# A selective scan in state order: the spread B made by transposes, the linear product moved into its bank

## The chip, the cores and the metric

The kernel runs on all 8 cores of one Trainium2 chip as one program. Each core has five engines that are used here: TensorE (PE), VectorE (DVE), ScalarE (ACT), GpSimd (POOL) and SyncE (SP), which only starts transfers. The metric is the device time of the slowest core in microseconds. The cores don't talk to each other.

## The reference

A sequence is normalised, goes through a state space layer with a gate, and beside that through a linear layer with a quantised weight and a low-rank part. Both are added to the input.

```
xn   = layernorm(x)                                   # x: 4 x 1024 x 256
xc   = silu(causal_conv4(xn) + conv_b)
dt   = softplus(xc @ Wd.T + bd);  Bm = xc @ Wb.T;  Cm = xc @ Wc.T    # 16 states
h    = exp(A * dt) * h + dt * xc * Bm                  # scan over time, A = -exp(log_a)
y    = sum over the 16 states of h * Cm
gate = sigmoid(xn @ Wg.T + bg)
ssm  = (y * gate) @ Wo.T + bo
w    = int4(kernel) * scale                            # round and clip
ffn  = xn @ w + bias + (xn @ a) @ b
out  = x + ssm + ffn
```

## The kernel before, in words

A core has one half of one sequence, 512 tokens (four tiles of 128) and 256 channels (two halves of 128 partitions). It also computes what it needs of the 512 tokens before, called the prefix, since the state at the start of its half (`h0`) hangs on them; for even cores the prefix counts as zero (`prefix_counts`). Everything is written by hand: the order of the code of each engine is the order of its queue, and semaphores join the engines.

The head goes once through both parts: statistics, transposes of the normalised tokens (`transposes`), convolution (half 0 on TensorE as products with diagonal taps, half 1 on VectorE), silu, the products for dt (`project_delta`), softplus, a running sum of the prefix deltas (`prefix_steps`) and `u` = dt * xc (`main_u`). TensorE runs 27 products on zeros ahead of that (`keep_busy`). Beside it GpSimd and VectorE quantise the weight into `Wff` (`quantise`). The B values of the prefix are split into three bf16 parts (`b_parts`), and B and C of the main part go to `bc_tok`.

Then come the 16 states, each in these steps:

- ScalarE makes the exponentials of state n (`state_exps`), three states ahead (`LEAD`), for prefix and main in one instruction per half.
- GpSimd multiplies the prefix part by u (`times_u`) and the main u by B (`times_b`, into `ub_tok`), of which ScalarE does one tile in three states of four (`times_b_last`).
- TensorE spreads B of state n over all partitions (`fill_b`, into `b_ps`, bank 0): one bf16 product of `b_parts` with `pick`. It transposes `ub_tok` by halves into a ring of three banks (`turn_ub`).
- VectorE multiplies the prefix part by the spread B and sums it into `h0` (`start_state`, line 614), then scans both halves (`scan`, line 641).
- TensorE transposes the states (`turn_states`), ScalarE scales them by C (`times_c`), and TensorE sums them over the states into two banks by transposes (`sum_states`), one state behind.

The gate's products stand in iterations 0 and 1 (`project_gate`). State 15 is scanned in two halves of tokens; VectorE scales it, adds state 14 to it, and one sum takes both. The linear products xn @ `Wff` (`linear`) go straight into the banks of the output tiles, the last of them between the last transposes and the last sums; the products with Wo are added on top. GpSimd prepares `xb` = x + biases, VectorE adds it at the end, and three transfers store the four tiles.

What sets the order on TensorE in iteration n, before: second half of `turn_ub(n+1)`, `fill_b(n+1)`, `sum_states(n-1)`, `turn_states(n)`, first half of `turn_ub(n+2)`. On ScalarE: `times_c(n-1)`, the tile of `times_b_last(n+3)`, `state_exps(n+3)`. Each engine takes its queue strictly in that order.

## Time and profile before

| what | value |
|---|---|
| median of the runs | 120.88 us (fastest 120.77) |
| the profiled execution | 121.47 us |
| its slowest core | core 7, span 119.9 us |
| spans of the cores | 115.6 to 119.9 us |
| busy on core 7 | PE 100.9, DVE 93.3, ACT 78.9, POOL 76.9 us |

A span is the time from a core's first instruction to its last; the profiled execution's own time is larger by what lies around it. A busy engine isn't always a bound: three engines are above nine tenths busy through most of the states, so the waits in the timelines tell more than the sums. All times in the rows are microseconds from the start of the core's span.

### The profile page before, as it was taken

To read this page: it belongs to the slowest core of one execution; us is meant where nothing else is said; L and a number is where in the kernel's file an instruction comes from. 1 tells how busy PE (TensorE), PEld (TensorE's weight loads), DVE (VectorE), ACT (ScalarE), POOL (GpSimd) and SP (SyncE) were. 2 spreads that over 40 slices of the span, in tenths; PEclk is the share of its full clock that TensorE was granted. 3 is DMA by queue.
4 is the path that set the end of the run, shared out by engine and by line. 5 is a ranking of instruction groups with operands and counts; after the bars stand their busy time and mean duration, and the time that the engine had idled before them with its cause. 6 is when DMAs were issued, how large, how long until landed. Compare 5 with 4: busy or idle time off the path is not lost.

```text
span 119.9 us, 2237 instructions; the slowest of 8 cores (115.6 to 119.9 us)
## 1 busy us (share of the span) xinstructions
PE 100.9 (84%) x541; PEld 68.4 (57%) x541; DVE 93.3 (78%) x168; ACT 78.9 (66%) x134; POOL 76.9 (64%) x102
## 2 busy tenths in 40 slices
PE   4993999999908969996988989889887977799891
PEld 1342446434208856454767757677567865687680
DVE  0068764897998097968399999999999999998541
ACT  0047526149466199199999999999999999531000
POOL 2017427821808059949999999999999999930000
PEclk9999599999995555799999999999999999999999
DMA  1898400000000000000000000000000000000005
GB/s 27 220 265 207 128 4 3 0 0 5 3 0 3 0 0 0 0 0 0 5 0 3 0 0 0 5 0 3 0 0 5 3 0 0 0 5 0 0 0 175
DMA packets 3819, 3.21 MB, mean 27 GB/s; under 512 B 976, under 2 KB 3664, under 8 KB 3808
## 3 DMA queue, kind: packets, MB, share of 16 engines
q1 hardware_dynamic: 2656, 2.26, 6.8%
q10 hardware_dynamic: 1152, 0.81, 2.6%
q8 instruction: 5, 0.08, 0.3%
q14 instruction: 6, 0.05, 0.2%
HBM read 2.55 MB, written 0.52 MB: 26 GB/s over the span
## 4 chain that ended last, share of the span: by engine, by line
PE 45%; issue 17%; DVE 16%; ACT 13%; DMA 5%; DVEq 1%; ACTq 1%
DVE hist L641 11%; PE banks L772 7%; PE banks L787 6%; PE banks L828 6%; ACT exps L453 5%; ACT hc_tok L463 5%; DMA cols_sb<-cols 5%; PE banks L875 5%; PE banks L861 4%; PE banks L943 3%; PE banks L850 3%; PE banks L837 2%; PE banks L759 2%; DVE exps L614 2%; PE banks L813 2%
## 5 line engine op out<-in xcount | busy, mean ns | idle before, releaser
L361 POOL TENSOR_TENSOR exps<-exps,u 128x1024 f32<-128x1024 f32 (+1 forms) x18 | 38.1, 2124 | 7.0 <-ACT exps L453 7.0
L641 DVE TENSOR_TENSOR_SCAN hist<-exps,h,banks 128x512 f32<-128x512 f32 (+1 forms) x32 | 38.1, 1233 | 0.1
L453 ACT ACTIVATE exps<-steps,a_col 128x1024 f32<-128x1024 f32 x32 | 36.8, 1259 | 0.0
L463 ACT ACTIVATE hc_tok<-banks,bc_tok 128x256 f32<-128x256 f32 x60 | 25.3, 601 | 3.6 <-PE banks L861 3.6
L614 DVE SCALAR_TENSOR_TENSOR exps<-exps,prefix_counts_sb,banks 128x512 f32<-128x512 f32 x32 | 22.7, 746 | 5.5 <-PE banks L802 4.3
L828 PE MATMUL banks<-ident_sb,ub_tok 128*128 128x128 f32 x128 | 20.5, 294 | 6.4 <-DVE hist L641 5.2
L372 POOL TENSOR_SCALAR ub_tok<-u_tok,bc_tok 128x256 f32<-128x256 f32 x48 | 22.1, 477 | 3.3 <-DVE bc_tok L715 3.3
L828 PEld LDWEIGHTS banks<-ident_sb,ub_tok 128*128 128x128 f32 x128 | 15.6, 151 | 9.6 <-issue 9.6
L875 PE MATMUL banks<-ident_sb,hc_tok 128*128 128x128 f32 x120 | 17.7, 280 | 1.6 <-ACT gate_t L477 0.8
L861 PE MATMUL banks<-ident_sb,hist 128*128 128x128 f32 x128 | 17.1, 273 | 0.2 <-DVE hist L641 0.2
L875 PEld LDWEIGHTS banks<-ident_sb,hc_tok 128*128 128x128 f32 x120 | 12.8, 141 | 7.3 <-issue 7.0
L861 PEld LDWEIGHTS banks<-ident_sb,hist 128*128 128x128 f32 x128 | 14.4, 141 | 1.5 <-issue 1.4
L884 PE MATMUL banks<-warm 128*128 128x512 bf16 x27 | 7.6, 448 | 1.7 <-POOL warm L309 1.7
L772 PE MATMUL banks<-xn,taps 128*128 128x512 f32 x16 | 8.4, 665 | 0.2 <-issue 0.2
L787 PE MATMUL banks<-xc,WdT 128*128 128x512 f32 x16 | 7.5, 601 | 0.3 <-issue 0.2
L471 ACT ACTIVATE ub_tok<-u_tok,bc_tok 128x256 f32<-128x256 f32 x12 | 7.6, 630 | 0.0
L541 DVE BATCH_NORM_STATS2 stats<-x_tok 128x6 f32<-128x256 f32 x8 | 2.8, 410 | 6.1 <-DMA x_tok<-x 6.1
L802 PE MATMUL banks<-b_parts,pick_sb 48*128 48x512 bf16 x16 | 6.6, 414 | 0.0
L406 ACT ACT_TABLE_LOAD x1 | 1.3, 1283 | 7.7 <-DMA cols_sb<-cols 7.7
L884 PEld LDWEIGHTS banks<-warm 128*128 128x128 bf16 x27 | 2.9, 111 | 5.9 <-issue 3.9
L378 POOL TENSOR_TENSOR u<-prefix_delta,xc 128x512 f32<-128x512 f32 x2 | 3.1, 1588 | 4.7 <-ACT prefix_delta L440 4.7
L772 PEld LDWEIGHTS banks<-xn,taps 128*128 128x128 f32 x16 | 3.3, 221 | 4.0 <-issue 4.0
(104 smaller groups left out, 112.3 us busy)
## 6 DMA issues: line engine op xcount, KB each, us to landing
x_tok<-x ACTq DMA_DIRECT2D x2, 256.0 KB, 7.3
x_tok<-x SPq DMA_DIRECT2D x2, 256.0 KB, 6.0
WdT<-wd_t SPq DMA_DIRECT2D x1, 256.0 KB, 10.8
kern_sb<-kern ACTq DMA_DIRECT2D x1, 256.0 KB, 10.9
bias_sb<-bias SPq DMA_DIRECT2D x1, 256.0 KB, 7.8
WgT<-wg_t SPq DMA_DIRECT2D x1, 256.0 KB, 8.0
WoT<-wo_t SPq DMA_DIRECT2D x1, 256.0 KB, 8.2
out<-xn_tok SPq DMA_DIRECT2D x1, 256.0 KB, 2.2
```

What stands on the lines that cost most here:

```text
L361: nc.gpsimd.tensor_tensor(eu, eu, u[:, PREFIX, halves], ALU.mult).then_inc(eu_ready, halves.stop - halves.start)
L372: ins = nc.gpsimd.tensor_scalar(ub_tok_slot(n)[:, tt], u_tok[:, tt], bc_tok[:, tt, n:n + 1], 0.0, ALU.mult, ALU.add)
L453: nc.scalar.activation(exps[:, n % EXPS, h].rearrange("p c t -> p (c t)"), steps[:, h].rearrange("p c t -> p (c t)"), ACT.Exp, scale=a_col ...
L463: ins = nc.scalar.activation(hc_tok[:, n % 2, tt], hT_ps[:, tt], ACT.Identity, scale=bc_tok[:, tt, STATE + n:STATE + n + 1])
L614: nc.vector.scalar_tensor_tensor(out=eu, in0=eu, scalar=prefix_counts[:], in1=b_ps, op0=ALU.mult, op1=ALU.mult, accum_out=h0[:, n, h:h + 1 ...
L641: nc.vector.tensor_tensor_scan(hist_slot(n)[:, h, tok], decays(n, h)[:, tok], ub_ps(i)[:, tok], start, ALU.mult, ALU.add).then_inc(scanned, 1)
L772: ins = nc.tensor.matmul(conv_ps(c), taps[:, k], conv_tokens(c, h, k), start=(k == 0), stop=(k == TAPS - 1))
L787: ins = nc.tensor.matmul(delta_ps(c, e), WdT[:, h, e * P:(e + 1) * P], xc[:, c, h], start=(h == 0), stop=(h == HALVES - 1))
L828: ins = nc.tensor.transpose(ub_ps(i)[:, tt * P:(tt + 1) * P], ub_tok_slot(n)[:, tt, h * P:(h + 1) * P], ident[:])
L861: ins = nc.tensor.transpose(hT_ps[:, tt, h * P:(h + 1) * P], hist_slot(n)[:, h, tt * P:(tt + 1) * P], ident[:])
L875: ins = nc.tensor.matmul(y_ps(j)[:, h, t * P:(t + 1) * P], hc_tok[:, n % 2, 2 * j + t, h * P:(h + 1) * P], ident[:], is_transpose=True, st ...
L884: nc.tensor.matmul(banks[:, bank], warm[:, 0:P], warm[:], start=True, stop=True)
```

## The change

**Spread B.** The three bf16 parts, `pick` and their products are gone. The prefix B is projected by token (`project_bp`, 16 columns per tile) and copied to `bp_tok` in float32; `fill_b` is four transposes of a broadcast column instead of one product. It now stands ahead of the second half of `turn_ub(n+1)` in iterations 0 to 11.

**Head.** 36 warm-up products instead of 27, and two more behind the first transposes; the main transposes ahead of the low-rank product; the last three steps of the quantiser behind `main_u`; the prefix scan reads its zero from PSUM; the projection to `bc_tok` ahead of the transposes of u; VectorE makes all four tiles of `ub_tok` of state 0, and ScalarE copies `u_tok` behind that; ScalarE takes two tiles of `ub_tok` of state 1 instead of one; the table of exp is loaded right behind the last softplus. State 0 is started and scanned half by half.

**Linear pieces.** In iterations 12, 13 and 14 the linear product of one output tile goes into the first half of bank 0, once VectorE has read the spread B there. ScalarE copies it to `linear_sb` at the end of its iteration, and `fill_b` of the next state waits for that copy (`linear_copied`). GpSimd adds the copies to `xb`. The fourth tile's product goes straight to bank 0 ahead of the last transposes.

**Last state.** ScalarE scales it half by half, as all others; TensorE sums states 14 and 15 apart; the first output tile stands between the two last sums.

The core of the diff:

```
-    WARM_UPS = 27
-    ACT_UB = [n for n in range(1, STATE) if n % 4]
+    WARM_UPS = 36
+    ACT_TILES = [0, 2] + [1 if n % 4 else 0 for n in range(2, STATE)]
...
+    COPIED = 3
+    FIRST_LINEAR = STATE - 1 - COPIED
...
+        linear_ps = banks[:, 0, 0:D]
...
+        zero_ps = banks[:, 7, T - 1:T]
...
-                                    ALU.add).then_inc(xb_ready, 1)
+                                    ALU.add).then_inc(xb_link, 1)
+            for tt in range(COPIED):
+                pool.wait_ge(linear_copied, tt + 1)
+                pool.wait_ge(xb_link, 1)
+                nc.gpsimd.tensor_tensor(xb[:, tt], xb[:, tt], linear_sb[:, tt], ALU.add).then_inc(xb_ready, 1)
...
+            nc.scalar.activation(table_loaded[:, 2:3], steps[:, 0, PREFIX, 0:1], ACT.Exp)
...
-            act.wait_ge(u_turned, 1)
             for j in reversed(range(PAIRS)):
+                act.wait_ge(ub_first, 2 * (PAIRS - j))
...
                         state_exps(n + LEAD, h)
+                if FIRST_LINEAR <= n < FIRST_LINEAR + COPIED:
+                    act.wait_ge(linear_done, n - FIRST_LINEAR + 1)
+                    nc.scalar.copy(linear_sb[:, n - FIRST_LINEAR], linear_ps).then_inc(linear_copied, 1)
+            times_c(STATE - 1, 0)
+            times_c(STATE - 1, 1)
...
+                nc.vector.memset(zero_ps, 0.0).then_inc(zero_made, 1)
...
             def times_b_first():
-                dve.wait_ge(u_tok_ready, 1)
                 dve.wait_ge(bc_ready, 1)
-                for tt in range(TT // 2, TT):
-                    ins = nc.vector.tensor_scalar(ub_tok_slot(0)[:, tt], u_tok_ps(1)[:, (tt - TT // 2) * D:
-                                                                                      (tt - TT // 2 + 1) * D],
-                                                  bc_tok[:, tt, 0:1], None, ALU.mult)
-                ins.then_inc(ub_first_dve, 1)
-
-            def scan(n):
+                for j in reversed(range(PAIRS)):
+                    dve.wait_ge(u_turned, PAIRS - j)
+                    for t in range(2):
+                        nc.vector.tensor_scalar(ub_tok_slot(0)[:, 2 * j + t], u_tok_ps(j)[:, t * D:(t + 1) * D],
+                                                bc_tok[:, 2 * j + t, 0:1], None, ALU.mult).then_inc(ub_first, 1)
...
-                dve.wait_ge(zeros_set, 1)
+                dve.wait_ge(zero_made, 1)
                 nc.vector.tensor_tensor_scan(steps[:, h, PREFIX, 1:T], prefix_delta[:, h, 0:T - 1],
-                                             steps[:, h, PREFIX, 0:1].broadcast_to([P, T - 1]), 0.0,
+                                             zero_ps.broadcast_to([P, T - 1]), 0.0,
...
-            quantise()
+            quantise_residual()
             prefix_steps(0)
             prefix_steps(1)
             main_u(0)
             main_u(1)
-            dve.wait_ge(b_done, 1)
-            nc.vector.tensor_copy(b_parts[:], b_prefix_ps).then_inc(b_high, 1)
-            dve.wait_ge(b_high, 1)
-            nc.vector.tensor_tensor(b_rest, b_prefix_ps[0:2 * BROWS], b_parts[0:2 * BROWS],
-                                    ALU.subtract).then_inc(b_less_high, 1)
-            dve.wait_ge(b_less_high, 1)
-            nc.vector.tensor_copy(b_parts[0:2 * BROWS], b_rest).then_inc(b_middle, 1)
-            dve.wait_ge(b_middle, 1)
-            nc.vector.tensor_tensor(b_parts[0:BROWS], b_rest[0:BROWS], b_parts[0:BROWS],
-                                    ALU.subtract).then_inc(b_ready, 1)
+            quantise_rest()
...
             times_b_first()
+            dve.wait_ge(bp_done, 1)
+            nc.vector.tensor_copy(bp_tok[:], bp_tok_ps).then_inc(bp_ready, 1)
             dve.wait_ge(rest_loaded, 16 * 3)
-            for n in range(STATE):
-                start_state(n)
-                scan(n)
-
-            n = STATE - 1
-            for j in range(PAIRS):
-                dve.wait_ge(summed, PAIRS * (n - 2) + j + 1)
-                dve.wait_ge(hc_ready, PAIRS * (n - 1) + j + 1)
-                dve.wait_ge(hist_turned, PAIRS * n + j + 1)
-                for tt in (2 * j, 2 * j + 1):
-                    ins = nc.vector.scalar_tensor_tensor(out=hc_tok[:, n % 2, tt], in0=hT_ps[:, tt],
-                                                         scalar=bc_tok[:, tt, STATE + n:STATE + n + 1],
-                                                         in1=hc_tok[:, (n - 1) % 2, tt],
-                                                         op0=ALU.mult, op1=ALU.add)
-                ins.then_inc(last_hc_ready, 1)
+            for h in range(HALVES):
+                start_state(0, h)
+                scan(0, h)
+            for n in range(1, STATE):
+                for h in range(HALVES):
+                    start_state(n, h)
+                parts = 1 if n < STATE - 1 else PAIRS
+                for j in range(parts):
+                    for h in range(HALVES):
+                        scan(n, h, j, parts)
...
             def fill_b(n):
                 if n >= 1:
                     pe.wait_ge(h0_ready, HALVES * n)
-                nc.tensor.matmul(b_ps, pick[:, n:n + 1].broadcast_to([PARTS * BROWS, P]), b_parts[:],
-                                 start=True, stop=True).then_inc(b_filled, 1)
+                if n > FIRST_LINEAR:
+                    pe.wait_ge(linear_copied, n - FIRST_LINEAR)
+                for tt in range(TT):
+                    ins = nc.tensor.transpose(b_ps[:, tt * P:(tt + 1) * P],
+                                              bp_tok[:, tt, n:n + 1].broadcast_to([P, P]), ident[:])
+                ins.then_inc(b_filled, 1)
...
+            def linear(tt, into):
+                pe.wait_ge(wff_ready, 1)
+                for h in range(HALVES):
+                    ins = nc.tensor.matmul(into, own_tokens(MAIN, h)[:, tt * P:(tt + 1) * P], Wff[:, h],
+                                           start=(h == 0), stop=(h == HALVES - 1 and tt < COPIED))
+                if tt < COPIED:
+                    ins.then_inc(linear_done, 1)
...
-            project_b()
+            project_bc()
             turn_u()
-            project_bc()
-            pe.wait_ge(b_ready, 1)
-            pe.wait_ge(pick_made, 1)
+            project_bp()
+            pe.wait_ge(bp_ready, 1)
             fill_b(0)
             turn_ub(0, 0)
...
-            for n in range(STATE):
-                if n + 1 < STATE:
+            for n in range(STATE - 1):
+                if FIRST_LINEAR <= n:
+                    pe.wait_ge(h0_ready, HALVES * (n + 1))
+                    linear(n - FIRST_LINEAR, linear_ps)
                     turn_ub(n + 1, 1)
                     fill_b(n + 1)
+                else:
+                    fill_b(n + 1)
+                    turn_ub(n + 1, 1)
                 if n < HALVES:
                     project_gate(n)
-                if 0 < n < STATE - 1:
+                if n > 0:
                     for j in range(PAIRS):
                         sum_states(n - 1, j)
                 for j in range(PAIRS):
                     turn_states(n, j)
-                    if n == STATE - 1 and j == 0:
-                        linear(0, 1)
-                if n == STATE - 1:
-                    linear(1, 0)
-                    linear(1, 1)
                 if n + 2 < STATE:
                     turn_ub(n + 2, 0)
-                if n == STATE - 2:
-                    pe.wait_ge(wff_ready, 1)
-                    pe.wait_ge(scanned, HALVES * (STATE - 1))
-                    linear(0, 0)
-            for j in range(PAIRS):
-                sum_states(STATE - 1, j)
+            pe.wait_ge(h0_ready, HALVES * STATE)
+            linear(TT - 1, out_tile(TT - 1))
+            turn_states(STATE - 1, 0)
+            sum_states(STATE - 2, 0)
+            sum_states(STATE - 2, 1)
+            turn_states(STATE - 1, 1)
+            sum_states(STATE - 1, 0)
             pe.wait_ge(wo_loaded, 16)
-            for j in range(PAIRS):
-                pe.wait_ge(yg_ready, j + 1)
-                for t in range(2):
-                    tok = (2 * j + t) * P
-                    for h in range(HALVES):
-                        ins = nc.tensor.matmul(out_tile(2 * j + t), yg[:, h, tok:tok + P], WoT[:, h],
-                                               start=False, stop=(h == HALVES - 1 and (j, t) != (0, 0)))
-                    if j == 1 or t == 1:
-                        ins.then_inc(out_done, 1)
+
+            def project_out(tt):
+                pe.wait_ge(yg_ready, tt // 2 + 1)
+                for h in range(HALVES):
+                    ins = nc.tensor.matmul(out_tile(tt), yg[:, h, tt * P:(tt + 1) * P], WoT[:, h],
+                                           start=(h == 0 and tt in (0, 2)), stop=(h == HALVES - 1 and tt != 0))
+                if tt > 0:
+                    ins.then_inc(out_done, 1)
+
+            project_out(0)
+            sum_states(STATE - 1, 1)
+            project_out(1)
+            project_out(2)
+            project_out(3)

How it stands on the engines. TensorE in the head, before, from the last convolution (L772) and deltas (L787) over the parts of B (L795), u (L813), bc (L850) and the first spread B (L802):

```order
L787 MATMUL banks<-xc,WdT 128x512 x6
L795 MATMUL banks<-xc,WbcT 48x512 x2
L813 MATMUL banks<-ident_sb,u 128x128 x8
L850 MATMUL banks<-WbcT,xc 128x32 x8
L802 MATMUL banks<-b_parts,pick_sb 128x512
L828 MATMUL banks<-ident_sb,ub_tok 128x128 x16
L802 MATMUL banks<-b_parts,pick_sb 128x512
```

and now (L775 deltas, L843 bc, L806 u, L784 bp, L794 spread B, L820 `turn_ub`, L828 gate):

```order
L775 MATMUL banks<-xc,WdT 128x512 x6
L843 MATMUL banks<-WbcT,xc 128x32 x8
L806 MATMUL banks<-ident_sb,u 128x128 x8
L784 MATMUL banks<-WbcT,xc 128x16 x8
L794 MATMUL banks<-ident_sb,bp_tok 128x128 x4
L820 MATMUL banks<-ident_sb,ub_tok 128x128 x12
L794 MATMUL banks<-ident_sb,bp_tok 128x128 x4
L820 MATMUL banks<-ident_sb,ub_tok 128x128 x4
L828 MATMUL banks<-xn,WgT 128x512 x2
```

The product for bc moved ahead of the transposes of u and a narrow one for bp behind them, and the spread B is four transposes.

TensorE in iterations 12 and 13, before (L828 `turn_ub`, the end of one iteration and the beginning of the next in one row, L802 spread B, L875 sums, L861 `turn_states`):

```order
L828 MATMUL banks<-ident_sb,ub_tok 128x128 x8
L802 MATMUL banks<-b_parts,pick_sb 128x512
L875 MATMUL banks<-ident_sb,hc_tok 128x128 x8
L861 MATMUL banks<-ident_sb,hist 128x128 x8
L828 MATMUL banks<-ident_sb,ub_tok 128x128 x8
```

and now (L820 `turn_ub`, L835 linear, L794 spread B, L865 sums, L854 `turn_states`):

```order
L820 MATMUL banks<-ident_sb,ub_tok 128x128 x4
L835 MATMUL banks<-Wff,xn 128x256 x2
L820 MATMUL banks<-ident_sb,ub_tok 128x128 x4
L794 MATMUL banks<-ident_sb,bp_tok 128x128 x4
L865 MATMUL banks<-ident_sb,hc_tok 128x128 x8
L854 MATMUL banks<-ident_sb,hist 128x128 x8
```

The linear product stands ahead of the second half of `turn_ub`, and the spread B, which in these iterations stays behind it, overwrites it.

ScalarE in iterations 12 and 13, before:

```order
L471 ACTIVATE ub_tok<-u_tok,bc_tok 128x256 [waits ub_turned]
L453 ACTIVATE exps<-steps,a_col 128x1024 [waits scanned] x2
L463 ACTIVATE hc_tok<-banks,bc_tok 128x256 [waits summed,hist_turned]
L463 ACTIVATE hc_tok<-banks,bc_tok 128x256
L463 ACTIVATE hc_tok<-banks,bc_tok 128x256 [waits summed,hist_turned]
L463 ACTIVATE hc_tok<-banks,bc_tok 128x256
```

and now:

```order
L471 ACTIVATE ub_tok<-u_tok,bc_tok 128x256 [waits ub_turned]
L452 ACTIVATE exps<-steps,a_col 128x1024 [waits scanned] x2
L523 COPY linear_sb<-banks 128x256 [waits linear_done]
L462 ACTIVATE hc_tok<-banks,bc_tok 128x256 [waits summed,hist_turned]
L462 ACTIVATE hc_tok<-banks,bc_tok 128x256
L462 ACTIVATE hc_tok<-banks,bc_tok 128x256 [waits summed,hist_turned]
L462 ACTIVATE hc_tok<-banks,bc_tok 128x256
L523 COPY linear_sb<-banks 128x256 [waits linear_done]
```

The copy of the linear piece stands behind the exponentials of state 15 (L452) and, one iteration on, behind the four products of state 12.

## Rows read from the trace of the kernel before

**Rows 1.** The list of cores: span, mean granted clock of TensorE.

```profile
core 1: 117.7 us, clock 0.957
...
core 7: 119.9 us, clock 0.929
```

**Rows 2.** Timeline of TensorE, core 7, head: start us, us, what.

```profile
1.73 7.56 PE L884 MATMUL banks<-warm 128*128 128x512 bf16 x27 [1.73 <-POOL warm L309]
11.38 1.58 PE L759 MATMUL banks<-ident_sb,xn_tok 128*128 128x128 f32 x8 [2.09 <-ACT xn_tok L413]
...
36.40 1.94 PE L813 MATMUL banks<-ident_sb,u 128*128 128x128 f32 x8 [3.33 <-DVE u L695]
...
43.31 3.71 PE L828 MATMUL banks<-ident_sb,ub_tok 128*128 128x128 f32 x16 [1.18 <-ACT ub_tok L504]
...
47.49 2.87 PE L837 MATMUL banks<-xn,WgT 128*128 128x512 f32 x4
```

**Rows 3.** Timeline of VectorE, core 7, head and states 0 to 3.

```profile
28.91 0.43 DVE L679 TENSOR_SCALAR q_val<-q_val 128x512 f32<-128x512 f32 x1
...
31.47 3.39 DVE L688 TENSOR_TENSOR_SCAN steps<-prefix_delta,steps 128x511 f32<-128x511 f32 x2
34.78 1.26 DVE L695 TENSOR_TENSOR u<-steps,xc 128x512 f32<-128x512 f32 x2
...
42.17 0.88 DVE L622 TENSOR_SCALAR ub_tok<-banks,bc_tok 128x256 f32<-128x256 f32 x2
42.96 0.74 DVE L614 SCALAR_TENSOR_TENSOR exps<-exps,prefix_counts_sb,banks 128x512 f32<-128x512 f32 x1
...
49.08 2.45 DVE L641 TENSOR_TENSOR_SCAN hist<-exps,h,banks 128x512 f32<-128x512 f32 x2
...
58.83 0.75 DVE L614 SCALAR_TENSOR_TENSOR exps<-exps,prefix_counts_sb,banks 128x512 f32<-128x512 f32 x1 [2.44 <-PE banks L802]
```

**Rows 4.** Windows, core 7: busy us and count by engine, PEclk, DMA.

```profile
36.50:49.00 12.50, 11.32 (x44) 9.14 (x45) 8.46 (x17) 7.80 (x11) 8.20 (x11) 0.50 0.00 0
50.00:110.00 60.00, 53.05 (x377) 40.76 (x375) 55.01 (x89) 54.32 (x98) 53.56 (x58) 1.00 0.01 2
```

**Rows 5.** Timeline, core 1: the first transposes and the prefix scans.

```profile
11.27 1.06 PE L759 MATMUL banks<-ident_sb,xn_tok 128*128 128x128 f32 x8 [1.85 <-DVE xn_tok L554]
...
30.25 2.28 DVE L688 TENSOR_TENSOR_SCAN steps<-prefix_delta,steps 128x511 f32<-128x511 f32 x1
```

**Rows 6.** Timeline of TensorE, core 2, first transposes and the second spread B.

```profile
41.58 3.45 PE L828 MATMUL banks<-ident_sb,ub_tok 128*128 128x128 f32 x16 [1.17 <-ACT ub_tok L504]
44.96 0.39 PE L802 MATMUL banks<-b_parts,pick_sb 48*128 48x512 bf16 x1
```

**Rows 7.** Windows, core 2, the half microsecond in which the clock rose.

```profile
44.50:45.00 0.50, 0.50 (x5) 0.33 (x3) 0.50 (x1) 0.50 (x1) 0.50 (x1) 0.88 0.00 0
```

**Rows 8.** Timeline of ScalarE, core 7: first gate, and after the last exponentials.

```profile
50.52 0.69 ACT L477 ACTIVATE gate_t<-banks,cols_sb 128x512 f32<-128x512 f32 x1 [2.49 <-PE banks L837]
...
99.85 1.85 ACT L463 ACTIVATE hc_tok<-banks,bc_tok 128x256 f32<-128x256 f32 x4
```

**Rows 9.** Timeline of TensorE, core 7, around the start of state 13.

```profile
96.64 0.63 PE L828 MATMUL banks<-ident_sb,ub_tok 128*128 128x128 f32 x4 [0.64 <-DVE hist L641]
97.20 0.39 PE L802 MATMUL banks<-b_parts,pick_sb 48*128 48x512 bf16 x1
97.52 1.09 PE L875 MATMUL banks<-ident_sb,hc_tok 128*128 128x128 f32 x8
```

**Rows 10.** Timeline of both engines, core 7, the end.

```profile
108.57 1.38 DVE L641 TENSOR_TENSOR_SCAN hist<-exps,hist,banks 128x256 f32<-128x256 f32 x2 [0.31 <-DVE hist L641]
...
110.34 1.89 PE L844 MATMUL banks<-Wff,xn 128*128 128x256 f32 x8
...
113.63 3.69 PE L943 MATMUL banks<-WoT,yg 128*128 128x256 f32 x16 [0.52 <-DVE yg L739]
...
117.43 0.42 DVE L746 TENSOR_TENSOR xn_tok<-banks,xb 128x256 f32<-128x256 f32 x1 [0.44 <-PE banks L943]
```

143 lines of the change are left out of this document (60 added, 83 removed).

## The prediction

> **What bounds the kernel now.** I read the list of cores first. The time is that of the slowest core, and two cores stand out by clock as well as by span [rows 1]. The profiled execution took 121.47 us, 1.57 us more than core 7's span of 119.9; the median of the runs is 120.88, 0.59 us below the profiled one. I work in core 7's time and take the difference in span off 120.88.
>
> Then the timelines, engine by engine. From the first work of state 3 at 58.83 [rows 3] VectorE waits for nothing but 0.31 us between the scans of state 15 and ends them at 109.95 [rows 10]: 3.89 us a state, two products with the spread B and two scans. Two stretches before that are loose. TensorE idles 2.09 us ahead of the first transposes and 3.33 us ahead of the transposes of u [rows 2]; the clock drops to its lower level (1.2 GHz) after each, and the second time it stays there past 49 us [rows 4]. And state 3 itself waited 2.44 us for the spread B [rows 3], which stands on TensorE behind a sum that waits for ScalarE's gates. ScalarE is the quiet second bound: from its first gate at 50.52 it has no gap until the exponentials of state 15 are issued and the next operation starts at 99.85 [rows 8], 49.33 us of work that the change leaves as it is. When it ends, VectorE is already in state 13. That lag of ScalarE decides this case.
>
> **The head.** Core 1 starts its transposes at about the same time as core 7 but keeps the full clock, and reaches the prefix scans at 30.25 instead of 31.47 [rows 3, 5]. Nine more warm-ups at about 0.21 us (27 take 7.56 with the slower first ones [rows 2]) end at 11.2 and cover core 7's gap: 1.2 us. Setting the main transposes ahead of the low-rank product gives 0.1 more. Three steps of the quantiser (28.91 to 31.47, 2.56 us [rows 3]) move behind the products u, so the scans start as soon as the prefix deltas are there, at about 28.2. Each took 1.70 with two SBUF operands; with its zero in PSUM I take 1.24, the 128x512 scan with one PSUM operand (a pair is 2.45), and no gain as the other bound. The products u then end at 32.0 instead of 36.0. The moved steps now lie in front of bc_tok, which is ready long before: 34.6. Then 0.45 for the copies, four products into ub_tok at 0.44 [rows 3] to 36.9, 0.2 for bp_tok, and the four transposes of the spread B: the first product of state 0 starts at 38.5 instead of 42.96. The four splitting steps and the three-part product of B vanish from TensorE and VectorE, where they lay beside other work.
>
> The clock in there: the narrow products for bc and bp take the place of the first idle stretch, but from 34.9 to 37.3 TensorE waits for bp_tok. An idle stretch of 2.09 us dropped the clock on core 7; 1.85 us did not on core 1 [rows 5]. I take it as dropped, and as recovered some 4 to 5 us after the transposes resume: on core 2 it rose 3.0 us after [rows 6, 7], on core 7 only 5.9 us after [rows 2, 4]. At half clock four transposes take 0.93 (16 in 3.71), at full 0.45. This gives: spread B(0) and twelve transposes to 41.05, B(1) to 42.4, turned to 42.9, gate product at full clock to 44.7. ScalarE's first gate starts at 44.85 instead of 50.52: **5.67 us earlier**. State 3 starts 6.2 us earlier, at 52.6, as its B waits for the second gate.
>
> **Through the states** the four transposes cost TensorE 0.2 us more than the one bf16 product. That is covered: B is now made before the transposes of the second half, while VectorE scans, and TensorE's idle 0.6 us a state [rows 9] takes it. Where the cover is gone I count it below.
>
> **States 12 to 14, where a new wait is made.** The linear product goes to B's bank, ScalarE copies it out, and the next B waits for that copy. On ScalarE the copy of iteration 12 is queued behind the exponentials of state 15. Before, those are issued by 99.85, and B(13) was written at 97.20 [rows 8, 9]. So in the new kernel: exponentials issued at 99.85 - 5.67 = 94.2, copy 0.46 (a quarter of 1.85 [rows 8]) to 94.7, B(13) from 94.8. Without the wait B(13) would have stood at 97.20 - 6.2 = 91.0. **VectorE stands for about 4 us**, and TensorE is idle from about 91.0 to 94.8, 3.8 us. That is longer than the 3.33 us after which the clock fell, so I take it as fallen again. From 94.8 at half clock: B(13) to 95.75, sums of state 11 to 97.6, transposes of state 12 to 99.45. There, 4.7 us after the restart, I take the full clock back: ub_tok to 99.9, linear 0.92 (a quarter of 3.69 [rows 10]) to 100.85, ub_tok to 101.3. The second copy ends at 101.45 and B(14) at 102.1. State 13 ran on VectorE from 95.95 to 99.85, so it stands 2.3 us more. State 14 starts at 102.15; after B(14) sums, transposes and linear take TensorE to 105.05, the third copy ends at 105.7, B(15) at 106.35 and state 15 starts at 106.4, 0.35 late once more. Before, it started at 105.53.
>
> **The tail.** From the start of state 15 (105.53) to the end of the scans at 109.95 it was 4.42, and is again: 110.8. Before, 1.89 us of linear products stood between the last transposes and the last sums [rows 10], and from the last scan to the end it was 9.95. They go from there, but ScalarE's products stand in VectorE's place, and the second sum now waits behind the first output tile. Counted from the last scan: last transposes done at +0.7, first sum +1.1, first gated half +1.9, output tile 0 +2.8, second sum +3.4, tiles 1 to 3 at 0.92 each (16 matrix instructions in 3.69 [rows 10]) to +6.1, then 2.6 to the end, as from 117.3 to 119.9 before. In all 8.75, 1.2 us won. End at **119.55**, against 119.9. GpSimd's three additions of copied pieces run beside this.
>
> In one sum: 5.67 won at ScalarE, 3.45 lost by its lag (state 13 would start at 101.2 instead of 97.76, had ScalarE stayed where it was: 99.85, copy, hand-over and transposes), 0.8 by the two further copies, 2.3 by the half clock, 1.2 won at the tail. Predicted 120.88 - 0.3 = **120.6 us**.
>
> **The rivals.** (a) The clock holds in the wait of state 13. The longest idle stretch that left the clock full here is 1.85 us [rows 5]. Without the 2.3: 118.2. 12 in 100. (b) ScalarE comes in time, because it is not bound after all or the copy is issued sooner, so the copies cost nothing: state 15 at 99.3, end at 112.5, so 113.5 us. Against it stands ScalarE without a gap. 8 in 100. (c) The head also keeps the full clock, as on core 1 with 1.85 us: gates 0.95 us sooner, 119.7. 10 in 100. (d) The half clock returns later, after the second linear product, or lies over both gates of the head: 1.1 to 2.2 more, 121.7 to 122.8. 13 in 100. (e) **Slower**: the clock does not come back in states 13 and 14, because TensorE now stops for a copy in each. At half clock a state is 28 transposes at 0.232 and a linear product of 1.8, 8.3 us where VectorE needs 3.89; this gives about 126. It decides from the point where low clock lasts beyond B(14); in its favour, core 7's stretch after 36 us lasted 13 us [rows 4]. 10 in 100. (f) Transposes do not hold the clock. States 2 to 11 now hold nothing else, so TensorE would need 28 x 0.232 = 6.5 us a state, 2.6 over VectorE, in ten states: about 147 us. Against it, core 2's clock rose while nothing but transposes ran, before the next product at 44.96 [rows 6, 7]. 2 in 100.
>
> The Trainium skill, "TensorE: Matmul & The Clock Gate", Part 4: PE-mode transpose, says that transpose mode does not count as busy for the clock in the same way. By that rule the time would be that of (f); the trace of core 2 speaks against it.
>
> **How the numbers follow.** The main case has 45 in 100. Its own unknowns are the prefix scans (no gain: 0.9 more), and where in its 3.0 to 5.9 us the clock returns (1.7 less to 1.4 more, both places together): 119.0 to 122.3. The range of 8 in 10 takes in (a), (c), (d) and leaves out (b), (e), (f): 117.9 to 122.9. A measurement tells about 2% here, 118.5 and 123.3. Faster by that: (a), (b) and a little of the main case, 0.24. Slower: (e), (f), a little of (d), 0.14. The rest is 0.62.
>
> **What would show it.** VectorE's first product of state 0 near 38.5; ScalarE's first gate near 44.9 and without a gap to state 15's exponentials; an idle stretch of about 4 us on VectorE and TensorE ahead of B(13), released by the copy of linear_sb; a granted clock of 0.5 right behind it; a second wait of about 2 us ahead of state 14; 8.7 us from the last scan to the end. Wrong would make it a copy that is issued before state 15's exponentials, or a clock that stays full after that stretch.

## The result, and the profile after

| | before | after |
|---|---|---|
| median | 120.84 us (4 runs: 120.77, 120.80, 120.88 and one outlier of 506.56) | 122.09 us (4 runs, 121.78 to 122.31) |
| ratio | | 1.0103, interval 1.0075 to 1.0131 |
| profiled execution, its slowest core | 121.47, span 119.9 | 121.78, span 120.2 |

Run side by side with the kernel before, the changed kernel is 1% slower. The prediction was 120.6 us, a shade faster: the time lies inside its range, but on the other side of the kernel before. The size of the 1% hangs on three close runs of the kernel before. Run again beside the experiments, in three series, that kernel had medians of 121.43, 121.07 and 121.48 us. Against those, 122.09 would be 0.5 to 0.8% slower, but the changed kernel was not run in them again. All ratios here go by fast executions alone; an execution counts as slow when the four cores of one half of the chip are over 1% longer than the others at a lower clock, or when it is over 1.5% above the kernel's fastest.

The list of cores after (span, mean granted clock of TensorE), to set beside [rows 1]. The slowest core is now core 4:

```profile
core 2: 118.3 us, clock 0.955
core 3: 114.8 us, clock 0.985
core 4: 120.2 us, clock 0.943
core 5: 119.8 us, clock 0.940
```

All cores but core 3 are within two us of the slowest. TensorE's timeline on core 4 in the head (answers to [rows 2]; L843 bc, L806 u, L784 bp, L794 spread B, L820 `turn_ub`, L828 gate):

```profile
1.73 10.84 PE L874 MATMUL banks<-warm 128*128 128x512 bf16 x36 [1.73 <-POOL warm L305]
12.41 1.04 PE L747 MATMUL banks<-ident_sb,xn_tok 128*128 128x128 f32 x8
...
30.21 1.87 PE L843 MATMUL banks<-WbcT,xc 128*128 128x32 f32 x16
32.38 1.06 PE L806 MATMUL banks<-ident_sb,u 128*128 128x128 f32 x8 [0.30 <-DVE u L695]
33.28 1.89 PE L784 MATMUL banks<-WbcT,xc 128*128 128x16 f32 x16
36.18 1.09 PE L794 MATMUL banks<-ident_sb,bp_tok 128*128 128x128 f32 x4 [1.01 <-DVE bp_tok L710]
37.06 2.77 PE L820 MATMUL banks<-ident_sb,ub_tok 128*128 128x128 f32 x12
40.52 1.09 PE L794 MATMUL banks<-ident_sb,bp_tok 128*128 128x128 f32 x4 [0.69 <-DVE exps L616]
41.40 1.06 PE L820 MATMUL banks<-ident_sb,ub_tok 128*128 128x128 f32 x4
42.25 3.35 PE L828 MATMUL banks<-xn,WgT 128*128 128x512 f32 x4
```

No idle time is left ahead of the first transposes: the warm-ups cover it, and on this core end later than the gap did before (12.41 against 11.38). The same 36 warm-ups took 9.45 us on core 3, where the prefix scans also start 1.1 us sooner:

```profile
1.73 9.45 PE L874 MATMUL banks<-warm 128*128 128x512 bf16 x36 [1.73 <-POOL warm L305]
```

```profile
27.18 2.33 DVE L688 TENSOR_TENSOR_SCAN steps<-prefix_delta,banks 128x511 f32<-128x511 f32 x2 [0.83 <-ACT prefix_delta L439]
```

Back on core 4, the idle 3.33 us ahead of the transposes of u is 0.30. But the gate product takes 3.35 us, against 1.88 for the second gate product, at full clock. VectorE and ScalarE of the same core (answer to [rows 3, 8]):

```profile
28.27 2.33 DVE L688 TENSOR_TENSOR_SCAN steps<-prefix_delta,banks 128x511 f32<-128x511 f32 x2 [0.82 <-ACT prefix_delta L439]
...
37.45 0.75 DVE L616 SCALAR_TENSOR_TENSOR exps<-exps,prefix_counts_sb,banks 128x512 f32<-128x512 f32 x1 [1.41 <-PE banks L794]
...
53.75 0.75 DVE L616 SCALAR_TENSOR_TENSOR exps<-exps,prefix_counts_sb,banks 128x512 f32<-128x512 f32 x1 [2.43 <-PE banks L794]
```

```profile
45.76 0.69 ACT L478 ACTIVATE gate_t<-banks,cols_sb 128x512 f32<-128x512 f32 x1 [3.54 <-PE banks L828]
...
92.97 2.45 ACT L452 ACTIVATE exps<-steps,a_col 128x1024 f32<-128x1024 f32 x2
95.05 0.63 ACT L523 COPY linear_sb<-banks 128x256 f32<-128x256 f32 x1
99.02 1.69 ACT L462 ACTIVATE hc_tok<-banks,bc_tok 128x256 f32<-128x256 f32 x4 [3.34 <-PE banks L854]
```

The pair of prefix scans with its zero in PSUM takes 2.33 where it took 3.39, and state 0 starts 5.5 us earlier. The gate comes 4.8 us earlier, and the copy stands right behind the exponentials of state 15 with nothing idle ahead of it. From the first gate to the copy ScalarE takes 49.29 us, as it took 49.33 before to the operation in that place. The clock, windows of core 4 (answers to [rows 4]; busy us and count by engine, PEclk, DMA):

```profile
31.00:35.00 4.00, 3.70 (x34) 3.62 (x33) 3.50 (x9) 3.72 (x5) 1.15 (x1) 0.99 0.00 0
35.00:45.00 10.00, 8.30 (x30) 6.31 (x30) 8.10 (x16) 6.54 (x9) 8.44 (x10) 0.50 0.00 1
46.00:96.00 50.00, 41.80 (x331) 35.91 (x330) 41.27 (x66) 49.68 (x87) 46.80 (x53) 1.00 0.01 2
97.00:99.00 2.00, 2.00 (x12) 2.00 (x11) 2.00 (x5) 0.00 (x0) 1.86 (x3) 0.50 0.00 0
```

Half clock (1.2 GHz) from 35 to 45, full (2.4 GHz) through states 2 to 12, half again (96.4 to 99.8) behind the wait of state 13. Those states, on TensorE (answer to [rows 9]) and VectorE of core 4:

```profile
90.95 1.03 PE L835 MATMUL banks<-Wff,xn 128*128 128x256 f32 x4
91.81 0.60 PE L820 MATMUL banks<-ident_sb,ub_tok 128*128 128x128 f32 x4
95.82 0.62 PE L794 MATMUL banks<-ident_sb,bp_tok 128*128 128x128 f32 x4 [3.41 <-ACT linear_sb L523]
96.28 1.79 PE L865 MATMUL banks<-ident_sb,hc_tok 128*128 128x128 f32 x8
97.86 1.92 PE L854 MATMUL banks<-ident_sb,hist 128*128 128x128 f32 x8
```

```profile
96.62 0.75 DVE L616 SCALAR_TENSOR_TENSOR exps<-exps,prefix_counts_sb,banks 128x512 f32<-128x512 f32 x1 [4.89 <-PE banks L794]
...
102.57 0.75 DVE L616 SCALAR_TENSOR_TENSOR exps<-exps,prefix_counts_sb,banks 128x512 f32<-128x512 f32 x1 [2.16 <-PE banks L794]
...
106.85 0.75 DVE L616 SCALAR_TENSOR_TENSOR exps<-exps,prefix_counts_sb,banks 128x512 f32<-128x512 f32 x1 [0.49 <-PE banks L794]
...
109.88 1.38 DVE L639 TENSOR_TENSOR_SCAN hist<-exps,hist,banks 128x256 f32<-128x256 f32 x2 [0.31 <-DVE hist L639]
```

VectorE waits 4.89, 2.16 and 0.49 us ahead of states 13, 14 and 15, where it waited for nothing before. Core 3, which has full clock again from 39 us on, starts the same states after these waits:

```profile
92.84 0.75 DVE L616 SCALAR_TENSOR_TENSOR exps<-exps,prefix_counts_sb,banks 128x512 f32<-128x512 f32 x1 [4.90 <-PE banks L794]
...
97.12 0.75 DVE L616 SCALAR_TENSOR_TENSOR exps<-exps,prefix_counts_sb,banks 128x512 f32<-128x512 f32 x1 [0.49 <-PE banks L794]
```

The first wait is as long there; the second is 0.49. Its clock stayed at 1.00, although TensorE stood for 3.42 us (timeline and window of TensorE on core 3):

```profile
92.04 0.62 PE L794 MATMUL banks<-ident_sb,bp_tok 128*128 128x128 f32 x4 [3.42 <-ACT linear_sb L523]
```

```profile
92.00:101.00 9.00, 8.77 (x68) 7.76 (x69) 7.58 (x12) 3.88 (x10) 7.00 (x6) 1.00 0.01 2
```

### The profile page after: what moved, and what is told of

The parts are those of the page before. It is cut to its first block, busy times and chain, and to the rows that moved or that the text cites. A ratio compares the mean times of both kernels' runs of the same rounds, so it can differ in the third digit from the quotient of the medians.

```text
span 120.2 us, 2427 instructions; the slowest of 8 cores (114.8 to 120.2 us)
## 1 busy us (share of the span) xinstructions
PE 104.0 (86%) x620; PEld 77.6 (65%) x620; DVE 87.7 (73%) x164; ACT 81.5 (68%) x140; POOL 78.4 (65%) x104
## 4 chain that ended last, share of the span: by engine, by line
PE 59%; issue 14%; ACT 14%; DVE 9%; DVEq 1%; POOL 0%; ACTq 0%; POOLq 0%
PE banks L865 13%; PE banks L854 10%; PE banks L874 9%; ACT hc_tok L462 8%; PE banks L760 6%; PE banks L820 5%; PE banks L794 4%; ACT exps L452 4%; PE banks L933 3%; PE banks L828 3%; DVE hist L639 2%; DVE exps L616 2%; PE banks L775 2%; PE banks L747 1%; PE banks L835 1%
## 5 line engine op out<-in xcount | busy, mean ns | idle before, releaser
L639 DVE TENSOR_TENSOR_SCAN hist<-exps,h,banks 128x512 f32<-128x512 f32 (+1 forms) x32 | 38.2, 1233 | 0.5 <-DVE exps L616 0.5
L452 ACT ACTIVATE exps<-steps,a_col 128x1024 f32<-128x1024 f32 x32 | 36.6, 1249 | 0.0
L462 ACT ACTIVATE hc_tok<-banks,bc_tok 128x256 f32<-128x256 f32 x64 | 26.6, 567 | 9.1 <-PE banks L854 9.1
L616 DVE SCALAR_TENSOR_TENSOR exps<-exps,prefix_counts_sb,banks 128x512 f32<-128x512 f32 x32 | 22.6, 741 | 13.8 <-PE banks L794 13.3
L865 PE MATMUL banks<-ident_sb,hc_tok 128*128 128x128 f32 x128 | 19.9, 286 | 4.8 <-ACT hc_tok L462 3.0
L865 PEld LDWEIGHTS banks<-ident_sb,hc_tok 128*128 128x128 f32 x128 | 14.4, 144 | 9.9 <-issue 9.8
L820 PE MATMUL banks<-ident_sb,ub_tok 128*128 128x128 f32 x128 | 20.8, 293 | 0.0
L854 PE MATMUL banks<-ident_sb,hist 128*128 128x128 f32 x128 | 17.9, 282 | 0.2 <-DVE hist L639 0.2
L820 PEld LDWEIGHTS banks<-ident_sb,ub_tok 128*128 128x128 f32 x128 | 16.8, 153 | 0.5 <-issue 0.3
L854 PEld LDWEIGHTS banks<-ident_sb,hist 128*128 128x128 f32 x128 | 15.4, 147 | 1.5 <-issue 1.3
L794 PE MATMUL banks<-ident_sb,bp_tok 128*128 128x128 f32 x64 | 10.6, 293 | 5.4 <-ACT linear_sb L523 3.6
L874 PE MATMUL banks<-warm 128*128 128x512 bf16 x38 | 11.4, 471 | 1.7 <-POOL warm L305 1.7
L794 PEld LDWEIGHTS banks<-ident_sb,bp_tok 128*128 128x128 f32 x64 | 7.8, 147 | 6.4 <-issue 6.4
L874 PEld LDWEIGHTS banks<-warm 128*128 128x128 bf16 x38 | 4.4, 117 | 7.9 <-issue 5.5
L471 ACT ACTIVATE ub_tok<-u_tok,bc_tok 128x256 f32<-128x256 f32 x13 | 7.9, 613 | 0.1
L760 PE MATMUL banks<-xn,taps 128*128 128x512 f32 x16 | 7.4, 597 | 0.2 <-issue 0.2
L775 PE MATMUL banks<-xc,WdT 128*128 128x512 f32 x16 | 7.3, 599 | 0.0
```

The costliest lines, as they stand in the source:

```text
L452: nc.scalar.activation(exps[:, n % EXPS, h].rearrange("p c t -> p (c t)"), steps[:, h].rearrange("p c t -> p (c t)"), ACT.Exp, scale=a_col ...
L462: ins = nc.scalar.activation(hc_tok[:, n % 2, tt], hT_ps[:, tt], ACT.Identity, scale=bc_tok[:, tt, STATE + n:STATE + n + 1])
L616: nc.vector.scalar_tensor_tensor(out=eu, in0=eu, scalar=prefix_counts[:], in1=b_ps, op0=ALU.mult, op1=ALU.mult, accum_out=h0[:, n, h:h + 1 ...
L639: nc.vector.tensor_tensor_scan(hist_slot(n)[:, h, tok], decays(n, h)[:, tok], ub_ps(i)[:, tok], start, ALU.mult, ALU.add).then_inc(scanned, 1)
L760: ins = nc.tensor.matmul(conv_ps(c), taps[:, k], conv_tokens(c, h, k), start=(k == 0), stop=(k == TAPS - 1))
L794: ins = nc.tensor.transpose(b_ps[:, tt * P:(tt + 1) * P], bp_tok[:, tt, n:n + 1].broadcast_to([P, P]), ident[:])
```

## The experiments

Theory A: the head gains over 4 us, and the copies of states 13 to 15 take it all back, since the first is queued behind state 15's exponentials and the clock falls in the wait. Rivals: the loss lies in the head and its half clock; or ScalarE isn't a bound and the copies cost only their own length. Ratios below are to the kernel before, run beside it in the same series, so they compare better than medians. Experiments 1 to 4, 5 to 8, and 9 and 10 are one series each; the changed kernel's ratio is from a series of its own, and intervals reach up to 1% to either side, so smaller differences between series are not sure.

| kernel | median us | ratio, interval |
|---|---|---|
| changed kernel | 122.09 | 1.0103 (1.0075 to 1.0131) |
| e1_copy_early | 117.65 | 0.9703 (0.9658 to 0.9749) |
| e2_no_copies | 116.87 | 0.9618 (0.9538 to 0.9698) |
| e3_hold_13 | 120.14 | 0.9931 (0.9867 to 0.9995) |
| e4_hold_head | 122.88 | 1.0100 (1.0016 to 1.0184) |
| e5_warm27 | 121.83 | 1.0064 (1.0019 to 1.0109) |
| e6_wide_first | 120.62 | 0.9985 (0.9950 to 1.0019) |
| e7_quantise_first | 124.81 | 1.0317 (1.0221 to 1.0414) |
| e8_no_copies_tail | 115.99 | 0.9586 (0.9528 to 0.9644) |
| e9_both | 114.58 | 0.9436 (0.9376 to 0.9497) |
| e10_both_hold | 113.66 | 0.9365 (0.9317 to 0.9414) |

### The copy ahead of the exponentials

```
+                if FIRST_LINEAR <= n < FIRST_LINEAR + COPIED:
+                    act.wait_ge(linear_done, n - FIRST_LINEAR + 1)
+                    nc.scalar.copy(linear_sb[:, n - FIRST_LINEAR], linear_ps).then_inc(linear_copied, 1)
                 if n + LEAD < STATE and ACT_TILES[n + LEAD]:
                     times_b_last(n + LEAD)
...
```

> The changed kernel with one block of ScalarE's stream moved: the copy of the linear piece stands ahead of state n+3's times_b and exps (right after times_c) and no longer behind them. Theory A (the loss at states 13 to 15 is the copy's place in ScalarE's queue, and the second wait is the low clock that the first one brings): VectorE's start of state 13 waits about 2 us instead of 4.89, TensorE stands about 1 us instead of 3.41 and keeps its clock, the start of state 14 waits under 0.5 us, the scans of state 15 start near 102.5 instead of 106.85: about 117.8 us. Rival B (what was lost lies in the head, in the later gate, and the copies only move a wait that is there anyway): within 0.5 us of the changed kernel, 121.6 to 122.5. Rival C (only the second wait goes, since the first is the time of linear plus copy): about 120.3.

Measured 117.65 us. TensorE of its slowest core, 5, around the copy:

```profile
91.66 0.60 PE L820 MATMUL banks<-ident_sb,ub_tok 128*128 128x128 f32 x4
93.21 0.62 PE L794 MATMUL banks<-ident_sb,bp_tok 128*128 128x128 f32 x4 [0.95 <-ACT linear_sb L518]
93.67 1.04 PE L865 MATMUL banks<-ident_sb,hc_tok 128*128 128x128 f32 x8
```

TensorE stands 0.95 us and not 3.41, the sums behind it take 1.04 and not 1.79, and the scans' starts wait 2.44, 0.49 and 0.49. This core's gate was as late as in the changed kernel (45.55 against 45.76), and state 15 starts at 102.57 against 106.85: 4.28 us, against 4.35 expected. The copy's place in ScalarE's queue alone turns the change from 1% slower to 3% faster. The rivals fall: the loss is not in the head, and not the second wait alone went; the first fell from 4.89 to 2.44.

### No copies at all

The core of its edit; the three copies, GpSimd's three additions and the waits on both go as well (not shown):

```
-                if FIRST_LINEAR <= n:
-                    pe.wait_ge(h0_ready, HALVES * (n + 1))
-                    linear(n - FIRST_LINEAR, linear_ps)
-                    turn_ub(n + 1, 1)
-                    fill_b(n + 1)
-                else:
-                    fill_b(n + 1)
-                    turn_ub(n + 1, 1)
+                fill_b(n + 1)
+                turn_ub(n + 1, 1)
...
+            linear(0, out_tile(0))
+            linear(1, out_tile(1))
             turn_states(STATE - 1, 0)
...
             turn_states(STATE - 1, 1)
+            linear(2, out_tile(2))
             sum_states(STATE - 1, 0)
```

> The changed kernel without its copies: B of states 13 to 15 is filled without a wait on ScalarE, the three copies and GpSimd's three additions are gone, and all four linear pieces are made in banks that the last scans leave free, as the kernel before makes them. The changed order of the head stays. Theory A (the head gains over 4 us, states 13 to 15 give back over 7): no wait at states 13 to 15, the scans of state 15 start near 99.5, end near 104, then a tail of 9.5 to 10: about 115.3 us. Rival B (the head gains nothing that lasts): 120 to 121, that of the kernel before. Rival C (VectorE's gain is taken by ScalarE's or TensorE's next wait): 117 to 119.

Measured 116.87. The states are as expected: no wait ahead of 13 to 15 above 0.14 us, and state 15 starts at 98.5 to 99.5 on six cores. The tail was mis-sized: 11.2 to 11.5 us from the last scan to the end, not 9.5 to 10, as the linear products are back on TensorE at the end (2.75 us of them ahead of the last transposes). So the copies do buy something, 2.3 us at the tail. They cost 7.3 in their place (state 15 at 99.51 on core 6, whose gate is within 0.12 us of core 4's in the changed kernel, against 106.85), and 4.3 of that came from their place in a queue.

### TensorE kept busy in the wait of state 13

```
+                    if n == FIRST_LINEAR:
+                        pe.wait_ge(scanned, HALVES * (n + 1))
+                        keep_busy(ring_bank(HALVES * (n + 2)), 15)
                     fill_b(n + 1)
```

> The changed kernel with 15 added products on zeros in TensorE's stream, once, in the wait before B of state 13 (they go to a bank that is written anew afterwards). Nothing else is changed. Theory A (the second wait comes from the half clock which follows the 3.4 us in which TensorE stands): the granted clock stays at 1.00 through states 12 to 14, the start of state 13 is unchanged (near 96.6 on the slowest core) or 0.3 earlier, the start of state 14 waits about 0.5 us instead of 2.16: about 120.4 us. Rival B (the second wait is that of the second copy behind its queue, whatever the clock): clock at 1.00 and no change, 121.8 to 122.3. Rival C (the added products stand ahead of B when the copy is done): slower by up to 1 us, 122.5 to 123.

Measured 120.14. The slowest core, 3, on TensorE:

```profile
92.24 3.40 PE L874 MATMUL banks<-warm 128*128 128x512 bf16 x15
95.83 0.62 PE L794 MATMUL banks<-ident_sb,bp_tok 128*128 128x128 f32 x4 [0.18 <-ACT linear_sb L523]
96.28 1.04 PE L865 MATMUL banks<-ident_sb,hc_tok 128*128 128x128 f32 x8
```

B(13) is made at the same time as in the changed kernel (95.83 against 95.82), and VectorE waits 4.91 us for it. Only the clock differs, 1.00 from 92 to 100, and with it the second wait: 0.49 us on all eight cores, where it was 1.77 to 2.16 on seven of eight. That is the 1.7 us of the expectation, shown alone (2.16 less 0.49); the median fell by 1.95.

### Products on zeros in the head, behind project_bp

```
             project_bp()
+            keep_busy(3, 8)
             pe.wait_ge(bp_ready, 1)
```

> The changed kernel with 8 products on zeros added to TensorE's stream, once, behind project_bp and ahead of the wait for bp_tok's copy. Theory A (the first gate is late since the half clock from about 35 to 45 lies over the transposes, state 0's products and the gate product): the granted clock stays at 1.00 there, the first gate starts near 43.3 instead of 45.8, and the time falls by 2.0 to 2.4 us, to about 119.9. Rival B (the clock falls anyway somewhere before the gate, or another input of the gate is late): within 0.5 us of the changed kernel. Rival C (states 13 to 15 take back what the head gives, since the copies end ScalarE's queue, which then starts earlier too): the gain is under 1 us.

Measured 122.88 us: no gain, and the expectation missed. Windows and timeline of TensorE on the slowest core, 2:

```profile
31.00:33.00 2.00, 1.69 (x16) 1.61 (x16) 1.72 (x5) 1.99 (x4) 0.01 (x1) 1.00 0.00 0
33.00:35.00 2.00, 2.00 (x13) 2.00 (x13) 1.82 (x6) 1.22 (x2) 2.00 (x2) 0.56 0.00 0
```

```profile
32.42 2.69 PE L784 MATMUL banks<-WbcT,xc 128*128 128x16 f32 x16
34.95 3.57 PE L874 MATMUL banks<-warm 128*128 128x512 bf16 x8
38.32 1.06 PE L794 MATMUL banks<-ident_sb,bp_tok 128*128 128x128 f32 x4
```

The clock fell inside the narrow projection, with TensorE without a gap since the transposes of u began at 31.52, ahead of the wait that I had blamed. It fell between 33 and 35 us on five of the eight cores. The eight products then ran at half clock, 3.57 us, and B(0) starts at 38.32; core 0 of the changed kernel, whose prefix scans start 0.2 us later, has it at 35.61. So the wait for `bp_tok`, which the prediction names for the head's half clock, can't be its cause on these cores. On the other three the clock stayed full past 39 us and the eight products took about 1.9 us; two of those have their gate at 42.4 and 42.8. There the wait may have been the cause in the changed kernel, where the clock fell behind it on four cores. What sets this kernel's time is a core of the first kind, and core 2 also lost 0.7 us more at state 14, where it waits 2.88 us (half clock from 94.7 to 101.5). The next kernel tests the cause that is left for the early fall.

### Wide products ahead of the narrow projection

```
             turn_u()
+            keep_busy(3, 4)
             project_bp()
+            keep_busy(3, 3)
```

> The changed kernel with 7 products on zeros (512 columns, bf16) in the head: 4 between the transposes of u and the narrow projection project_bp, 3 behind it. The experiment with 8 of them only behind project_bp showed the clock fall at 33 to 35 us on five of eight cores, before those products. Theory A (what lowers the clock is the stretch of narrow products, 16 and 32 columns each, from 30.2 on together with the wait for bp_tok; wide products inside it keep it up): the granted clock stays at 1.00 on nearly all cores, the first gate starts 1.5 to 2.4 us earlier than in the changed kernel, at 42.5 to 43.5, although the first spread B starts 0.5 to 0.9 us later, and the time falls by about 1.5 us to 120.5. Rival B (the clock falls anyway, at about the same time, whatever runs): half clock over the added products, the first gate as late as before or 0.5 to 1.5 later, 122 to 123.5.

Measured 120.62 us (120.5 forecast). No core loses the clock before 39 us. Windows of core 2:

```profile
31.00:39.00 8.00, 6.43 (x49) 5.11 (x48) 6.16 (x15) 7.06 (x11) 4.46 (x5) 1.00 0.00 1
40.50:43.00 2.50, 2.50 (x5) 1.22 (x5) 2.50 (x6) 0.85 (x1) 2.50 (x4) 0.50 0.00 0
```

Four cores lose it at 39 to 41, about when TensorE has stood 1.69 us ahead of the second spread B, and their gate starts at 43.7 to 44.3. Four keep it, with the gate at 41.7 to 43.1, although TensorE stands there as long (1.69 us on core 5). Fewer products than in the last experiment (7 against 8), placed amid the narrow ones, give about 1.5 us where those behind gave nothing. So the early fall is tied to the stretch of narrow products. Whether their width does it, their type or how close they follow each other is not shown, as the added products differ in all of these.

### Fewer warm-ups

```
-    WARM_UPS = 36
+    WARM_UPS = 27
```

> The changed kernel with 27 warm-up products instead of 36, nothing else. In the changed kernel the transposes start with no gap behind the warm-ups, at 11.2 to 12.4, while their input is ready at 8.3 to 10.8. Theory A (nine warm-ups more than needed stand ahead of the transposes): the first transposes start at about 10.5, 0.5 to 1.5 us earlier by core, the prefix scans at 27 or earlier, and the time falls by 0.5 to 1 us, to about 121.2. Rival B (the cover is needed: the gap ahead of the transposes lowers the clock on some core, as on core 7 of the kernel before): the slowest core loses 1.2 us in the head and the time is the same or up to 1 us longer, 122 to 123.

The first transposes start at 9.4 to 11.2 and not at 11.2 to 12.4, and no core loses its clock ahead of 31 us. Yet the median is 121.83, and its interval overlaps the changed kernel's: inconclusive. Three cores have their gate at 40.5 to 40.8, but four, with the longer half clock, at 43.3 to 43.8. This trace is of the fastest of twelve executions, 120.22 us. In the six slowest (121.92 to 122.56) the slowest core has a mean clock of 0.928 or 0.929. That is what cores 5 and 7 of the kernel before had, which lost the clock once more at the gap ahead of the first transposes; in the changed kernel no core is under 0.939. This speaks for rival B, on one core at a time, but no timeline of those executions shows where the clock was lost. One core of eight that draws it is enough to set the time.

### The quantiser's last steps in front again

```
             quantise_residual()
+            quantise_rest()
             prefix_steps(0)
             prefix_steps(1)
             main_u(0)
             main_u(1)
-            quantise_rest()
```

> The changed kernel with the last three steps of the quantiser ahead of the prefix scans again, as in the kernel before; nothing else. Theory A (the head's gain is for the most part these steps, which are off the path behind the products u): the prefix scans start 1.9 to 2.1 us later (three steps in 2.3 less a short wait), the first gate about 2 us later, near 47.5, and so the start of state 13, since ScalarE's queue has no gap between them: 123.8 to 124.2 us. Rival B (a later head is made up, since ScalarE isn't bound or VectorE waits for it anyway): under 0.7 us more.

Measured 124.81, 2.7 us more than the changed kernel. The slowest core's first gate is at 48.31 (45.76) and its start of state 13 at 99.22 (96.62): 2.55 and 2.60. What the head loses, ScalarE's queue hands on in full to the copy, as the prediction had it. The time is 0.6 above the top of the forecast.

### The best version

> The kernel without copies of the second experiment with its tail put in another order: the linear product of output tile 2 stands behind the first sum of state 15, where TensorE waited 0.95 us for the gated half, and that of tile 1 behind the second sum. Expected: states as in that experiment (state 15 starts at 98.5 to 99.5 on most cores), and from the last scan to the end about 10.2 us instead of 11.2 to 11.6, so about 115.9 us against 116.9. Rival: the tail is bound by VectorE's gated products, no change.

Its edit, on the kernel without copies:

```
             linear(0, out_tile(0))
-            linear(1, out_tile(1))
...
-            linear(2, out_tile(2))
             sum_states(STATE - 1, 0)
+            linear(2, out_tile(2))
...
             sum_states(STATE - 1, 1)
+            linear(1, out_tile(1))
             project_out(1)
```

Measured 115.99. The tail is 10.0 to 10.9 instead of 11.2 to 11.5. The median is 0.9 lower, but the intervals of the two ratios overlap, so the gain in time rests on the tails of the traces. Then both findings together, without and with 5 products on zeros more (`keep_busy(5, 5)` ahead of iteration 0):

> The kernel without copies and with the other tail (115.99 us), and in the head the 7 products on zeros of the experiment before the last: 4 ahead of project_bp, 3 behind it. If the half clock of the head and the copies are two separate losses, their gains add: the products in the head brought the changed kernel from about 122.1 to 120.6, so 115.99 - 1.45 = about 114.5 us. If VectorE's or GpSimd's own queue bounds the states once the copies are gone, the gain is under 0.7: 115.3 to 116.

> As the kernel above, with 5 products on zeros more, behind the first three halves of ub_tok and ahead of the second spread B, where TensorE waited 1.69 us (core 2 of the run with 7 products) and where the clock fell on five of eight cores at 39 to 40. Expected: the granted clock stays at 1.00 on all cores to the second gate, the first gate at 41.7 to 43.1 on all of them where it was 43.7 to 44.3 on the cores that lost the clock, the slowest core 1.0 to 1.5 us shorter: about 113.4 us. Rival: the fall only moves behind the second spread B and lies over the gate product, no change: 114.5.

114.58 and **113.66 us**, 0.1 and 0.3 above the forecasts, and 6.3% below the kernel before in the last case. (Four cores, not five, had lost the clock in the run that the last expectation goes by.) The two losses were separate, and their cures add. Without the five products between two and five cores in each execution of that kernel have a mean clock of 0.985 or less; with them no core in four executions is under 0.996. In the last kernel the first gates are at 42.1 to 43.0 on all eight cores, and the spans 111.1 to 111.7. Core 3, timeline of TensorE:

```profile
36.05 1.73 PE L811 MATMUL banks<-ident_sb,ub_tok 128*128 128x128 f32 x12
37.62 1.24 PE L863 MATMUL banks<-warm 128*128 128x512 bf16 x5
39.47 0.62 PE L785 MATMUL banks<-ident_sb,bp_tok 128*128 128x128 f32 x4 [0.60 <-DVE exps L609]
39.92 0.60 PE L811 MATMUL banks<-ident_sb,ub_tok 128*128 128x128 f32 x4
40.36 1.88 PE L819 MATMUL banks<-xn,WgT 128*128 128x512 f32 x4
```

The added products fill an idle stretch and TensorE still stands 0.60 us behind them, so they cost nothing. The gate product takes 1.88 us, where it took 3.35 at half clock in the changed kernel.

## Why the prediction was wrong

**Right: the mechanism from the gate on.** Head won, state 13 lost, tail won. States 13, 14 and 15 start at 96.62, 102.57 and 106.85 (forecast 95.95, 102.15, 106.4). The waits are 4.89, 2.16 and 0.49 (about 4, 2.3, 0.35), and the experiments with the early copy and the held clock show each apart. The first wait is longer since VectorE, whose states 3 to 12 took 3.80 us each and not 3.89, came sooner; this changes nothing in the time, as it then waits for ScalarE. Rival (a), that the clock holds in the wait of state 13, came true on core 3 alone.

Rival (f), that transposes don't hold the clock, fell: the granted clock was 1.00 over 50 us (46 to 96) in which states 2 to 12 give TensorE little else. The Trainium skill, "TensorE: Matmul & The Clock Gate", Part 4: PE-mode transpose, says that a transpose does not count as TensorE being busy in the same way and that the full clock does not come on for it. Here the measurement differs, and the measurement decides.

**Right by luck: the prefix scans.** They start at 28.27 (28.2). But the first transposes, right behind the warm-ups, began at 12.41 on core 4 and not at 11.2, and from there to the scans it took 15.9 us and not 17.0. The two errors cancel: on core 3, whose warm-ups did end at 11.2 (1.73 + 9.45), the scans start at 27.18. State 0 then starts at 37.45 (38.5), mostly as the three moved steps of the quantiser took 1.8 us (31.93 to 33.73) and not 2.56. State 3, at 53.75 (52.6), is late by what the next paragraph tells.

**The step that failed: the clock in the head, and with it the term of 5.67 us won at ScalarE.** I let the clock fall in the wait for `bp_tok`, return 4 to 5 us after the transposes resume, and so put the gate product at full clock. It fell at 35.0 on core 4, while the narrow projection ran (to 35.17), on three cores at 33.5 to 33.7 already, and on the other four within 1.2 us behind the wait's end. It returned on core 4 at 45.2, 9.0 us after the transposes resumed at 36.18, when the gate product was as good as done. That product began at 42.25, before the 42.9 of the forecast, but took 3.35 us at half clock where the forecast had 1.8 at full. The gate starts at 45.76, not 44.85: 4.76 us won, not 5.67. The longest that I allowed was 5.9 us [rows 2, 4], and I took less than that for the slowest core, on the word of a core that was 2.6 us shorter. Rival (d), a half clock that returns later or lies over the gates, at 121.7 to 122.8, is the nearest to what was measured: it lay over the first gate product, though not over the second, and in state 13 it returned when forecast (99.8 against 99.45). The wait did not lower the clock on core 4, as it came later. The experiment with wide products among the narrow ones points to their stretch.

**The other terms.** Lag of ScalarE: state 13 came 0.67 later than forecast for a gate 0.91 later, since the clock fell at 96.4 only, when the spread B of state 13 was made. The tail is 8.94, not 8.75 (9.95 before): 1.0 won, not 1.2. In all the slowest span is 120.2 and not 119.55.

**From the span to the time.** That leaves 0.65 us, and the miss is 1.5. The rest lies in the step "120.88 - 0.3". The profiled execution of before stood 0.6 above its median; that of after stands 0.3 below its own, with spans of up to 120.5 to 120.8 in the other three. I had carried the one difference over as if it were the same for both. In all four executions after, and in the profiled one before, the time is 1.5 to 1.6 us above the span of the slowest core. So a span of 119.55 stood for about 121.1 us, and not for 120.6. The medians of the later series, 121.07 to 121.48, speak for 120.88 being a low reading of the kernel before. What the traces show beyond that: in the kernel before, six cores have their gate at 46.2 to 48.0 and only cores 5 and 7 at 50.2 and 50.5, while after the change seven of eight have a half clock of 6.8 to 10.2 us in the head and lose it again at state 13. A maximum over eight cores then comes close to its upper end in each run. How the 0.9 divides between the low reading and this is not measured apart; the last experiment, where no core loses the clock ahead of the tail, brings all eight spans within 0.6 us.

**So where did a head of 5 us go?** In core 4's time against core 7's of before, 4.76 was won at the gate. State 13 started 1.14 earlier, and not 6, since it waited 4.89; then waits of 2.16 and 0.49, less 0.19 by which the two states themselves are shorter, turn 1.14 earlier into 1.32 later at state 15. The tail takes 1.0 off, and the span is 0.3 longer.

## What to carry to other kernels

An engine that is never a bound in the sums can be one through the place of a single small operation: ask what stands ahead of a new copy in its queue, and who waits for it. Moving that copy by a few lines was worth 4.4 us here. And when the time is a maximum over cores, price a lost clock as if every core draws it, and look at each core's timeline, not at the slowest alone.
